# An attention kernel's division by the softmax sums: through DRAM and one product per batch, in place of transposes there and back

## The chip, the cores and the metric

The kernel runs on one core of a Trainium2 chip. Times are device microseconds (us) of that core from launch to end; lower is better. TensorE (PE in the profile) multiplies, VectorE (DVE), ScalarE (ACT) and GpSimd (POOL) work on whole tiles, and SyncE (SP) issues almost all transfers. Every engine takes its instructions in order and waits on semaphores.

## The reference

Shapes: x is 8 batches x 512 positions x 128 features, there are 16 heads of 8 features, and the hidden width of the gate is 384. All is float32.

```python
xn = layernorm(x)
Q, K, V = split(xn @ w_qkv)                 # 16 heads of 8
Q, K = rope(Q), rope(K)
attn = softmax(where(causal, Q @ K.T * 8 ** -0.5, -1e9))
s = (attn @ V).reshape(8, 512, 128) @ w_proj + b_proj
g = silu(ffn(xn))                           # gate, up, down with integer weights / 127
return x + s * g
```

The softmax divides by a sum per head and query. The kernel divides late: the exponentials go unnormalised into the product with V, a column of ones beside V gives the sum, and the quotient is taken of the result. That late division is what the change is about.

## The kernel before

**Stages.** Up to about 120 us the kernel normalises x, computes the gate of all batches (`gate_all`), the rotated Q and K (written to DRAM as three bf16 parts, `scratch`) and V (`v_all`). Then comes attention, the part that the change touches. For each batch b it has four steps, one for each group g of four heads. `attention_steps` (line 237) sets the same walk for every engine: two steps ahead, batches 0 and 1 written out, batches 2 to 6 in a loop, batch 7 written out, and three steps behind it (b = 8, g = 0 to 2) that finish what is late. So "step (b, 3)" is a place in the program on each of the five engines.

**One step on TensorE** (`step`, line 935) holds ten score tiles for the exponentials (`exp_tile`, line 855), five tiles of scores of the group two steps ahead, on which VectorE takes row maxima (`max_tile`, lines 874 and 878), the four products with V of the group one step behind (`values`, line 896) and a small transpose of the maxima (`transpose_shift`, line 907). The maxima go through GpSimd, which splits them in three bf16 parts (`shift_parts`, lines 399 to 405), that transpose, a copy by ScalarE into `mT`, and a transfer into rows of `QA` (line 310), which the next step's first `exp_tile` waits for (`shift_in`).

**One step on VectorE** is five row-maximum pieces t = 0 to 4 (`row_max`, lines 751 to 756) on two PSUM buffers, `m_ps0` and `m_ps1`: piece t waits for its `max_tile`, and `max_tile` t + 2 waits for piece t. Whatever else VectorE does stands between those pieces. ScalarE does ten exponentials and the copy of the maxima; GpSimd masks the diagonal blocks (line 431), and `values` waits for that.

**Three PSUM banks** take the exponential tiles in turn. `ITEMS` (line 180) lists what goes into them in order; an item waits until the one three places before has been emptied. Transposed sums ("sums"), the transpose back ("back") and the projection ("proj") are items of that ring too.

**The division before**, for batch b. The output of two groups (64 rows of values and 64 of sums, alternating by eight, `o_ps`) is copied to `OS` by ScalarE (`copy_o`, line 548) at the end of steps (b, 2) and (b + 1, 0). TensorE transposes `OS` in four 128 x 128 pieces (`transpose_sums`, line 916) in steps (b, 3) and (b + 1, 1). VectorE takes the reciprocal of the sums (line 727) and multiplies (line 730, `AN`, whose storage is `xnT`) after piece t = 2 of the same steps. In step (b + 1, 2) TensorE transposes `AN` back (`transpose_back`, line 923), ScalarE copies it to `AT` (line 571), and TensorE projects it at the end of the step (`project`, line 931, 32 products). VectorE adds the bias after t = 4 of that step (line 738, `sS`). GpSimd multiplies by the gate and adds x (`finish`, lines 441 and 444) at the end of step (b + 1, 3), and SP stores at the start of step (b + 2, 0). `OS`, `AT`, `sS` and `fo` lie in the storage of `ropc` and `rops`, and the profile shows them by those names.

**SyncE's queue**, in each step: four loads of `QA` and `KA` from `scratch` for the group three steps ahead (`load_aug`, line 298; they wait for the last exponential tile of the step before), then two transfers `QA<-mT`, and in step 0 the store.

Of the kernel before, what the change touches and what calls it, by code (L numbers as in the profile page):

```python
# [5 lines left out]
B, S, D = 8, 512, 128  # L6
# [46 lines left out]
def attn_ffn_block(nc, x, w_qkv, w_proj, b_proj, w_gate, w_up, w_down,  # L53
# [13 lines left out]
    with ctx:  # L67
# [3 lines left out]
        def sem(name):  # L71
# [34 lines left out]

        OS, AT, AN = ropc[:, 0, :], ropc[:, 1, :], xnT[:, :].rearrange("p (t d) -> p t d", t=TB)
# [35 lines left out]
            sem("shift_chain"), sem("msp_ready"), sem("mt_done"), sem("mt_copied"))  # L143
        tr_done, rl_ready, norm_ready, ant_done, at_copied = (
# [53 lines left out]
        def there(b, item):  # L198
            kind, g, k = item
            if kind == "exp":  # L200
                return exists(b, g)
            if kind == "shift":
                return exists(b, g + 1)
            if kind == "sums" and g == 3:
                return exists(b, g)
            return not isinstance(b, int) or 1 <= b <= B

        def emptied(b, item):
# [6 lines left out]
            if kind == "sums":  # L215
                return norm_ready, (b * 2 if g == 1 else b * 2 + 1)
            if kind == "back":
                return at_copied, b
            return s_ready, b
# [17 lines left out]
        def attention_steps(eng, step, tail=lambda: None):  # L237
# [12 lines left out]
            for g in range(3):  # L250
                step(B, g)
# [3 lines left out]
        def _(sp):  # L255
# [45 lines left out]
            def step(b, g):  # L301
                if not isinstance(b, int) or b >= 0:
                    load_aug(b, g + 3)
                if exists(b, g + 1):
# [12 lines left out]
                if g == 0 and (not isinstance(b, int) or b >= 2):  # L317
                    store(b - 2)

# [13 lines left out]
            store(B - 1)  # L333
# [4 lines left out]
        def _(pool):  # L338
# [74 lines left out]
            def step(b, g):  # L413
# [20 lines left out]
                if g == 3 and (not isinstance(b, int) or 1 <= b < B):  # L434
                    finish(b - 1)
# [15 lines left out]
        def _(act):  # L451
# [93 lines left out]
            def copy_o(b, half):  # L545
                wait(act, pv_done, b * (4 * NG) + 8 * half + 8)
                wait(act, tr_done, b * 2 + half)
                nc.scalar.activation(OS[:, :], bank[O_BANK][:, :], ACT.Copy).then_inc(o_copied, 1)

            def step(b, g):  # L550
                for k in range(TILES):
# [16 lines left out]
                    if k == 4 and g == 2 and (not isinstance(b, int) or b >= 1):  # L568
                        wait(act, ant_done, b)
                        wait(act, proj_done, b - 1)  # L570
                        nc.scalar.activation(AT[:, :], at("back", g), ACT.Copy).then_inc(at_copied, 1)
# [7 lines left out]
            attention_steps(act, step, tail)  # L579


        @block.vector
        def _(dve):
# [138 lines left out]
            def normalise(b, half):  # L722

                wait(dve, norm_ready, b * 2 + half)
                wait(dve, tr_done, b * 2 + half + 1)
                v = at("sums", 3 if half == 0 else 1).rearrange("p (t e w) -> p t e w", t=TB, w=2 * DH)
                nc.vector.reciprocal(rl[:, :, :], v[:, :, :, DH]).then_inc(rl_ready, 1)
                wait(dve, rl_ready, b * 2 + half + 1)
                wait(dve, ant_done, b)
# [4 lines left out]

            def projected(b):
                wait(dve, proj_done, b + 1)
                wait(dve, f_ready, b)
                nc.vector.tensor_tensor(sS[:, :, :], at("proj", 2).rearrange("p (t d) -> p t d", t=TB),  # L738
                                        bias[:, :].rearrange("p (o d) -> p o d", o=1).broadcast_to([P, TB, D]),
                                        ALU.add).then_inc(s_ready, 1)  # L740
# [19 lines left out]
            def step(b, g):  # L760
                later = not isinstance(b, int)
                for t in range(M_TILES):
                    if exists(b, g + 2):
                        row_max(b, g + 2, t)
                    if t == 2 and g == 1 and (later or b >= 1):
                        normalise(b - 1, 1)
                    if t == 2 and g == 3 and exists(b, g):
                        normalise(b, 0)
                    if t == 4 and g == 2 and (later or b >= 1):
                        projected(b - 1)  # L770
# [3 lines left out]
            wait(dve, s_ready, B)  # L774
            nc.vector.tensor_tensor(sS[:, :, :], sS[:, :, :], gate_all[:, NT - TB:NT, :], ALU.mult).then_inc(sg_ready, 1)
            dve.wait_ge(sg_ready, B)
            dve.wait_ge(out_written, 16 * (B - 1))
            nc.vector.tensor_tensor(fo[:, :, :], sS[:, :, :], x_all[:, NT - TB:NT, :], ALU.add).then_inc(f_ready, 1)
# [3 lines left out]
        def _(pe):  # L782
# [128 lines left out]
            def transpose_sums(b, g):  # L911
                halves = b * 2 + (1 if g == 3 else 0)
                wait(pe, o_copied, halves)
                wait_free(pe, b, "sums", g)
                for u in range(TB):
                    last = nc.tensor.transpose(at("sums", g)[:, u * P:(u + 1) * P], OS[:, u * P:(u + 1) * P], idf[:, :])  # L916
                last.then_inc(tr_done, 1)

            def transpose_back(b):
                wait(pe, norm_ready, b * 2)  # L920
                wait_free(pe, b, "back", 2)
# [102 lines left out]
```

## Time and profile before

| | |
|---|---|
| median of 3 runs | 358.78 us (358.72 to 360.02) |
| the profiled execution, its own time | 359.78 us |
| its span | 358.0 us |
| mean granted TensorE clock | 0.956 |
| HBM traffic | 16.27 MB read, 14.68 MB written |

The profile comes from one execution. Busy times count a matmul until its modelled end, so TensorE's busy share overstates how full it is; in the chain of waits the pieces follow each other without overlap, and durations on the chain are what a thing cost there. Starts of instructions that overlap on one engine give its real pitch. "SPq" is SyncE's queue: its pieces are the issue of a transfer, not the transfer.

### The profile page before, as it was taken

Reading aid. Unit: us, or ns where it says so; the run is one execution under the profiler, and the core shown is the slowest. Engines: PE = TensorE matmul, PEld = TensorE weight load, DVE = VectorE, ACT = ScalarE, POOL = GpSimd, SP = SyncE. Lnnn points to the kernel's source line nnn. Section 1 sums busy time; section 2 is a strip of 40 time slices with the busy share of each in tenths; the row PEclk is TensorE's granted clock in tenths of the full one; section 3 lists DMA queues with packets and bytes.
Section 4 is the critical chain, followed back from the end, with each engine's and each line's share of the span. In section 5 each row is a group of like instructions: output and inputs, shape, how many; then the busy total and the mean of one; then the engine's idle time right before and its main releaser. Section 6 shows DMA issues by size and latency. Waiting matters only on the chain.

```text
span 358.0 us, 11106 instructions
## 1 busy us (share of the span) xinstructions
PE 321.4 (90%) x3529; PEld 168.1 (47%) x3529; DVE 302.2 (84%) x430; ACT 260.6 (73%) x502; POOL 188.1 (53%) x350
## 2 busy tenths in 40 slices
PE   0878999999983879999999999999999999999882
PEld 0554666656661324444544535544543544544332
DVE  3899898888999959999999999999899899899112
ACT  1676766867641558898788887887887887888950
POOL 5124557575572424564584385385475466556550
PEclk9999999999997559999999999999999999999995
DMA  8700464554235431221141132123113113211002
GB/s 236 177 0 0 152 178 156 176 176 136 91 125 178 160 108 49 62 77 49 50 119 49 50 91 74 47 76 87 46 46 106 58 47 80 84 47 33 3 0 60
DMA packets 33391, 31.68 MB, mean 88 GB/s; under 512 B 5030, under 2 KB 26966, under 8 KB 33366
## 3 DMA queue, kind: packets, MB, share of 16 engines
q1 hardware_dynamic: 32790, 30.73, 28.4%
q10 hardware_dynamic: 576, 0.62, 0.6%
q8 instruction: 14, 0.23, 0.3%
q14 instruction: 11, 0.09, 0.1%
HBM read 16.27 MB, written 14.68 MB: 86 GB/s over the span
## 4 chain that ended last, share of the span: by engine, by line
PE 38%; issue 10%; DVE 10%; POOL 7%; ACT 3%; SPq 1%; DMA 1%; POOLq 1%; DVEq 0%; ACTq 0%
PE o_ps L896 13%; PE bank L855 9%; PE m_ps L878 7%; PE m_ps L874 4%; DVE rmax L751 3%; ACT PT L565 3%; POOL PT L431 3%; PE bank L931 2%; DVE rmax L753 1%; DVE rmax L754 1%; DVE xnT L730 1%; PE bank L923 1%; PE bank L916 1%; POOL rmid L401 1%; DMA KA<-scratch 1%
## 5 line engine op out<-in xcount | busy, mean ns | idle before, releaser
L565 ACT ACTIVATE PT<-bank 128x512 f32<-128x512 f32 x320 | 170.1, 600 | 31.4 <-PE bank L855 29.6
L431 POOL TENSOR_SCALAR_AFFINE_SELECT PT<-PT 128x512 f32<-128x512 f32 x128 | 79.3, 635 | 83.9 <-ACT PT L565 83.9
L855 PE MATMUL bank<-QA,KA 51*128 51x384 bf16 (+3 forms) x512 | 102.0, 307 | 1.9 <-DVE rops L738 0.5
L896 PE MATMUL o_ps<-PT,Vb 128*32 128x512 f32 (+3 forms) x1024 | 89.3, 445 | 0.2 <-POOL PT L431 0.2
L878 PE MATMUL m_ps<-KA,QA 48*128 48x384 bf16 (+3 forms) x512 | 82.0, 311 | 0.0
L751 DVE TENSOR_REDUCE rmax<-m_ps 128x2 f32<-128x1024 f32 x64 | 75.3, 1218 | 2.2 <-PE m_ps L878 2.0
L753 DVE TENSOR_REDUCE rmax<-m_ps 128x2 f32<-128x768 f32 x64 | 61.0, 954 | 9.8 <-PE m_ps L878 8.7
L874 PE MATMUL m_ps<-fall,pick 64*128 64x128 bf16 (+1 forms) x640 | 60.7, 214 | 8.9 <-DVE rmax L751 3.3
L371 POOL TENSOR_TENSOR PT<-PT 128x512 f32<-128x512 f32 x24 | 36.7, 1541 | 38.4 <-DVE PT L653 38.4
L855 PEld LDWEIGHTS bank<-QA,KA 51*128 51x128 bf16 x512 | 37.1, 96 | 39.5 <-ACT PT L565 13.5
L874 PEld LDWEIGHTS m_ps<-fall,pick 64*128 64x128 bf16 x640 | 31.3, 96 | 35.9 <-DVE rmax L756 12.4
L756 DVE TENSOR_REDUCE rmax<-m_ps 128x4 f32<-128x1024 f32 x32 | 39.0, 1217 | 1.3 <-PE m_ps L878 1.1
L878 PEld LDWEIGHTS m_ps<-KA,QA 48*128 48x128 bf16 x512 | 36.7, 98 | 0.0
L896 PEld LDWEIGHTS o_ps<-PT,Vb 128*32 128x32 f32 x1024 | 22.3, 108 | 26.6 <-issue 18.6
L754 DVE TENSOR_REDUCE rmax<-m_ps 128x2 f32<-128x256 f32 x64 | 26.6, 415 | 0.0
L802 PE MATMUL bank<-wdT,PT 128*128 128x128 f32 x192 | 23.5, 279 | 2.6 <-POOL PT L371 2.4
L802 PEld LDWEIGHTS bank<-wdT,PT 128*128 128x128 f32 x192 | 22.0, 192 | 4.4 <-POOL PT L371 2.6
L375 POOL TENSOR_TENSOR parts<-rest,parts 128x1024 f32 (+1 forms) x8 | 17.0, 2130 | 12.7 <-ACT parts L499 12.7
L541 ACT ACTIVATE mT<-bank 48x128 bf16<-48x128 bf16 x32 | 8.6, 270 | 16.7 <-PE bank L907 15.9
L738 DVE TENSOR_TENSOR rops<-bank,bias 128x512 f32<-128x512 f32 x8 | 5.5, 692 | 14.4 <-PE bank L931 14.4
L677 DVE TENSOR_TENSOR roped<-ropc,rops 128x1024 f32<-128x1024 f32 x8 | 17.1, 2133 | 0.7
L818 PE MATMUL m_ps<-xnT,wuT 128*128 128x512 f32 x32 | 16.4, 595 | 1.0 <-DVE rops L672 1.0
(97 smaller groups left out, 404.8 us busy)
## 6 DMA issues: line engine op xcount, KB each, us to landing
scratch<-parts SPq DMA_DIRECT2D x16, 384.0 KB, 3.1
QA<-scratch SPq DMA_DIRECT2D x64, 96.0 KB, 2.4
KA<-scratch SPq DMA_DIRECT2D x64, 96.0 KB, 2.5
scratch<-parts SPq DMA_DIRECT2D x16, 256.0 KB, 3.4
x_all<-in_x SPq DMA_DIRECT2D x4, 512.0 KB, 7.3
scratch<-parts SPq DMA_DIRECT2D x16, 128.0 KB, 2.7
out_y<-rops SPq DMA_DIRECT2D x8, 256.0 KB, 2.4
QA<-mT SPq DMA_DIRECT2D x64, 6.0 KB
```

Of the source, the lines that this page charges most:

```text
L371: nc.gpsimd.tensor_tensor(hT[:, c, :], t1[:, c, :], ups[:, c, :], ALU.mult).then_inc(h_ready, 1)
L431: nc.gpsimd.affine_select(out=blk, in_=blk, compare_op=ALU.is_ge, fill=0.0, base=0, pattern=[[0, GH], [1, P]], channel_multiplier=-1).then ...
L565: nc.scalar.activation(dst, src, ACT.Exp, scale=SCALE).then_inc(exp_done, 1)
L751: last = nc.vector.tensor_reduce(top[:, :, t, 3], src[:, :, :], AX.X, ALU.max)
L753: nc.vector.tensor_reduce(top[:, :, t - 2, 2], src[:, :, 0:384], AX.X, ALU.max)
L754: last = nc.vector.tensor_reduce(top[:, :, t - 2, 0], src[:, :, 384:512], AX.X, ALU.max)
L756: last = nc.vector.tensor_reduce(top[:, :, :, 1], src[:, :, :].rearrange("p r (h k) -> p r h k", h=2), AX.X, ALU.max)
L802: last = nc.tensor.matmul(bank[1][:, u * P:(u + 1) * P], hT[:, c, u * P:(u + 1) * P], wdT[:, c, :], start=(c == 0), stop=(c == HC - 1))
L855: last = nc.tensor.matmul(at("exp", g, k)[:, col:col + S - P * j], KA[at_row:at_row + rows, g, h // 2, P * j:P * (j + 1)], QA[at_row:at_ro ...
L874: nc.tensor.matmul(out, pick[rows, f, :], fall[rows, 0:out.shape[1], :], start=(f == 0), stop=False, skip_group_check=True)
L878: last = nc.tensor.matmul(dst[:, r, col:col + P * (i + 1)], QA[HALF * r:HALF * r + ROWS, slot, h, P * i:P * (i + 1)], KA[HALF * r:HALF * r ...
L896: last = nc.tensor.matmul(bank[O_BANK][32 * c:32 * c + 32, P * j:S], Vb[:, j, half, c, gl, :], PT[:, gg % 2, c, KEY_COL[j]:KEY_COL[j] + S ...
```

## The change

For batches 0 to 6 the division goes another way. New tiles are `FT` and `SU` (128 x 512), `LS` and `LR` (128 x 64), and two DRAM tensors, `stage` (2 x 128 x 512) and `rstage` (16 x 512).

- SP writes `OS` to `stage` (`stage_o`, 256 KB for each half): half 0 in step (b, 3), half 1 in step (b + 1, 1), behind the loads and ahead of the `QA<-mT` transfers of the step.
- Behind `QA<-mT` of step (b + 1, 1), SP waits for both and reads back: the sums as 128 x 64 into `LS`, the values as 128 x 512 into `FT`, with heads and features in the order of the projection (`move_o`).
- VectorE takes the reciprocal `LR` of `LS` (128 x 64) after piece t = 0 of step (b + 1, 2). SP writes it to `rstage` behind that step's `QA<-mT` (`stage_r`, 32 KB), and in step (b + 1, 3), behind the loads, reads it back into `SU`, each head's row eight times (`spread_r`, 256 KB).
- VectorE multiplies `FT` by `SU` into `AT` (128 x 512) after piece t = 2 of step (b + 1, 3).
- TensorE projects `AT` in step (b + 2, 0), behind `transpose_shift`, and VectorE adds the bias after t = 1 of that step. GpSimd's `finish` is at the end of step (b + 2, 0), and the store in step (b + 2, 1).

Batch 7 keeps transposes there and back, now in `m_ps0` and `m_ps1`, which no row maximum needs by then, the first four behind step (7, 3), the rest behind step (8, 0). The "sums" and "back" items leave the ring, and "proj" moves in it. ScalarE's copy to `AT` is gone for batches 0 to 6. Of the three steps behind the last batch one is left.

```diff
-                if k_ == 4 and g_ % 2 == 1:
-                    ITEMS.append(("sums", g_, 0))
-                if k_ == 4 and g_ == 2:
-                    ITEMS.append(("back", g_, 0))
-                if k_ == 9 and g_ == 2:
+                if k_ == 2 and g_ == 0:
                     ITEMS.append(("proj", g_, 0))
...
+                if g == 1 and moves:
+                    stage_o(b - 1, 1)
+                if g == 3 and moves:
+                    spread_r(b - 1)
+                if g == 3 and (not isinstance(b, int) or 0 <= b < B - 1):
+                    stage_o(b, 0)
...
+                if g == 1 and moves:
+                    move_o(b - 1)
+                if g == 2 and moves:
+                    stage_r(b - 1)
...
-                if g == 0 and (not isinstance(b, int) or b >= 2):
+                if g == 1 and (not isinstance(b, int) or 2 <= b < B):
                     store(b - 2)
+
+            def stage_o(b, half):
+                wait_apart(sp, o_copied, b * 2 + half + 1, wi_in, 48)
+                wait_apart(sp, moved, b * 32, wi_in, 48)
+                sp.dma_start(stage[half], OS).then_inc(staged, 16)
+
+            def move_o(b):
+                wait_apart(sp, staged, b * 32 + 32, wi_in, 48)
+                wait_apart(sp, divided, b, wi_in, 48)
+                rows = stage.rearrange("f (n k d) s -> k d (f n) s", k=2, d=DH)
+                sp.dma_start(LS[:, :], rows[1, 0].rearrange("h (c w) -> h c w", c=DH)).then_inc(moved, 16)
+                sp.dma_start(FT[:, :], rows[0].rearrange("d h s -> h d s")).then_inc(moved, 16)
+
+            def stage_r(b):
+                wait_apart(sp, inverted, b + 1, wi_in, 48)
+                wait_apart(sp, spread, b * 16, wi_in, 48)
+                sp.dma_start(rstage.rearrange("h (c w) -> (h c) w", c=DH), LR[:, :]).then_inc(r_staged, 16)
+
+            def spread_r(b):
+                wait_apart(sp, r_staged, b * 16 + 16, wi_in, 48)
+                wait_apart(sp, divided, b, wi_in, 48)
+                sp.dma_start(SU[:, :], rstage.rearrange("h (o s) -> h o s", o=1)
+                             .broadcast_to([H, DH, S])).then_inc(spread, 16)
...
-                if g == 3 and (not isinstance(b, int) or 1 <= b < B):
-                    finish(b - 1)
+                if g == 0 and (not isinstance(b, int) or b >= 2):
+                    finish(b - 2)
...
-                wait(act, tr_done, b * 2 + half)
+                if isinstance(b, int) and b == B - 1 and half == 1:
+                    wait(act, tr_done, 1)
+                else:
+                    wait(act, staged, b * 32 + 16 * half)
...
+            def invert_sums(b):
+                wait(dve, moved, b * 32 + 32)
+                nc.vector.reciprocal(LR[:, :], LS[:, :]).then_inc(inverted, 1)
+
+            def divide(b):
+                wait(dve, spread, b * 16 + 16)
+                wait(dve, proj_done, b)
+                nc.vector.tensor_tensor(AT[:, :], FT[:, :], SU[:, :], ALU.mult).then_inc(divided, 1)
...
+                    if t == 0 and g == 2 and (later or 1 <= b < B):
+                        invert_sums(b - 1)
+                    if t == 2 and g == 3 and (later or 1 <= b < B):
+                        divide(b - 1)
+                    if t == 1 and g == 0 and (later or b >= 2):
+                        wait(dve, f_ready, b - 2)
+                        projected(b - 2, at("proj", 0), sS[:, :, :])
...
+                if g == 0 and (not isinstance(b, int) or b >= 2):
+                    wait(pe, divided, b - 1)
+                    wait_free(pe, b, "proj", 0)
+                    project(b - 2, AT, at("proj", 0))
```

**VectorE, steps 2 and 3 of the loop.** Before, the bias (L738) stands behind the last maxima of step 2, and the reciprocal and product of half 0 (L727, L730) in step 3:

```order
L756 TENSOR_REDUCE rmax<-m_ps 128x4 [waits m_done]
L738 TENSOR_TENSOR rops<-bank,bias 128x512 [waits f_ready,proj_done]
...
L751 TENSOR_REDUCE rmax<-m_ps 128x2 [waits msp_ready]
...
L727 RECIPROCAL rl<-bank 128x32 [waits tr_done]
L730 TENSOR_TENSOR xnT<-bank,rl 128x4x64 [waits ant_done,rl_ready]
```

Now the first piece of step 2 is followed by the reciprocal of all sums, which waits for two transfers, and the third of step 3 by the product, which waits for another:

```order
L794 TENSOR_REDUCE rmax<-m_ps0 128x2 [waits msp_ready]
L37 ISA
L760 RECIPROCAL LR<-LS 128x64 [waits moved]
...
L797 TENSOR_REDUCE rmax<-m_ps1 128x2
L37 ISA
L765 TENSOR_TENSOR ropc<-FT,SU 128x512 [waits proj_done,spread]
```

Both new instructions stand ahead of row maxima; the bias now stands between t = 1 and t = 2 of step 0.

**TensorE, step 0 of the loop.** The transposes of steps 1, 2 and 3 are gone, and the projection stands here, between the transposed maxima and the fourth score tile, with a wait for the divided batch:

```order
L956 MATMUL bank<-idh,msp 32x128
L37 REGISTER_ALU [waits divided]
L963 MATMUL bank<-wp,ropc 32x128 [waits exp_done]
L963 MATMUL bank<-wp,ropc 32x128 x15
L37 REGISTER_ALU
L904 MATMUL bank<-QA,KA 128x512 [waits exp_done]
```

**SyncE, step 3 of the loop.** Before, the two `QA<-mT` follow the four loads, each of the other steps has the same six transfers, and step 0 the store besides:

```order
L298 DMA KA<-scratch 48x1024
L43 REGISTER_ALU
L310 DMA QA<-mT 3x8x128 [waits wi_in,e_done,mt_copied]
L310 DMA QA<-mT 3x8x128
```

Now two transfers of 256 KB and three more waits stand between the loads and `QA<-mT`:

```order
L296 DMA KA<-scratch 48x1024
L43 REGISTER_ALU
L349 DMA SU<-rstage 128x1x512 [waits wi_in,divided,r_staged]
L43 ISA
L43 REGISTER_ALU [waits o_copied,wi_in]
L332 DMA stage<-ropc 128x512 [waits moved,wi_in]
L43 REGISTER_ALU
L315 DMA QA<-mT 3x8x128 [waits wi_in,e_done,mt_copied]
L315 DMA QA<-mT 3x8x128
```

The loads of step 3 keep their place, and `QA<-mT` has moved behind what the division needs.

## Rows read from the trace of the kernel before

**Rows 1.** The page: busy time, share of the span, instructions.

```profile
PE 321.4 (90%) x3529; PEld 168.1 (47%) x3529; DVE 302.2 (84%) x430; ACT 260.6 (73%) x502; POOL 188.1 (53%) x350
```

**Rows 2.** Busy time by stretch: PE, PEld, DVE, ACT, POOL, granted clock, DMA.

```profile
226.57:254.47 27.90, 27.35 (x397) 13.42 (x392) 25.93 (x34) 23.41 (x48) 16.34 (x39) 1.00 0.23 68
...
310.20:338.57 28.37, 27.28 (x386) 12.68 (x378) 19.92 (x27) 24.18 (x49) 17.06 (x41) 1.00 0.14 40
```

**Rows 3.** The chain of waits from 226 to 256: start, us, what.

```profile
226.57 0.87 PE bank L931 x32
...
243.97 0.59 PE bank L916 x4
...
250.78 0.59 PE bank L923 x4
```

**Rows 4.** Timeline of TensorE: start, us, instruction, idle before it and releaser.

```profile
234.11 0.23 PE L874 MATMUL m_ps<-fall,pick 64*128 64x64 bf16 x4
...
240.32 0.23 PE L874 MATMUL m_ps<-fall,pick 64*128 64x64 bf16 x4
...
243.02 0.23 PE L907 MATMUL bank<-idh,msp 128*32 128x128 bf16 x2 [0.45 <-POOL msp L405]
```

**Rows 5.** Timeline of VectorE over the same stretch.

```profile
227.51 0.69 DVE L738 TENSOR_TENSOR rops<-bank,bias 128x512 f32<-128x512 f32 x1 [0.69 <-PE bank L931]
...
231.59 0.35 DVE L727 RECIPROCAL rl<-bank 128x32 f32<-128x32 f32 x1
...
232.31 0.95 DVE L753 TENSOR_REDUCE rmax<-m_ps 128x2 f32<-128x768 f32 x1
...
234.70 2.36 DVE L751 TENSOR_REDUCE rmax<-m_ps 128x2 f32<-128x1024 f32 x2
...
240.90 2.36 DVE L751 TENSOR_REDUCE rmax<-m_ps 128x2 f32<-128x1024 f32 x2
243.95 0.96 DVE L753 TENSOR_REDUCE rmax<-m_ps 128x2 f32<-128x768 f32 x1 [0.69 <-PE m_ps L878]
```

**Rows 6.** Two lines of VectorE: shortest, median, longest in ns, starts, forms.

```profile
L624 DVE RECIPROCAL rstd<-rstd x2: 193/244/294, 9.4 to 29.7; 128x8 f32<-128x8 f32 x1, 128x24 f32<-128x24 f32 x1
...
L778 DVE TENSOR_TENSOR rops<-rops,x_all x1: 693/693/693, 354.6 to 354.6; 128x512 f32<-128x512 f32 x1
```

**Rows 7.** Timeline of SyncE's queue: the issues of transfers in steps 3, 1, 2.

```profile
226.02 0.33 SPq L298 DMA_DIRECT2D QA<-scratch  x1
...
227.54 0.32 SPq L298 DMA_DIRECT2D KA<-scratch  x1
230.16 1.50 SPq L310 DMA_DIRECT2D QA<-mT  x2
...
243.85 1.52 SPq L310 DMA_DIRECT2D QA<-mT  x2
247.20 0.33 SPq L298 DMA_DIRECT2D QA<-scratch  x1
```

**Rows 8.** From issue to landing: first loads (L298), then writes to scratch (L285).

```profile
DMA to landing us min/median/max: 2.0/2.4/3.2
...
DMA to landing us min/median/max: 2.6/2.8/4.0
```

**Rows 9.** Two lines with two SBUF inputs in the stage before attention.

```profile
L371 POOL TENSOR_TENSOR PT<-PT x24: 1264/1272/2252, 16.8 to 102.0; 128x512 f32<-128x512 f32 x24
...
L677 DVE TENSOR_TENSOR roped<-ropc,rops x8: 1225/2326/2372, 28.6 to 105.8; 128x1024 f32<-128x1024 f32 x8
```

**Rows 10.** The chain of waits at the end, from 330 to 358.

```profile
337.66 0.92 PE bank L931 x32
...
338.60 0.70 DVE rops L738
...
344.49 1.22 POOL PT L431 x2
```

More of the change, by code:

```diff
@@ L203, in there @@
                 return exists(b, g + 1)
-            if kind == "sums" and g == 3:
-                return exists(b, g)
-            return not isinstance(b, int) or 1 <= b <= B
+            return not isinstance(b, int) or 2 <= b <= B
         def emptied(b, item):
@@ L214, in emptied @@
                 return mt_copied, b * NG + g + 2
[L215 to L219, printed above, removed]
+            return s_ready, b - 1
         def wait_free(eng, b, kind, g, k=0):
@@ L249, in attention_steps @@
                 step(B - 1, g)
-            for g in range(3):
-                step(B, g)
+            step(B, 0)
         @block.sync
@@ L303, in step @@
                     load_aug(b, g + 3)
+                moves = not isinstance(b, int) or 1 <= b < B
+                if g == 1 and moves:
[4 more added lines that the diff above has]
+                    stage_o(b, 0)
                 if exists(b, g + 1):
@@ L567, in step @@
                         copy_shift(b, g + 1)
[L568 to L571, printed above, removed]
                 if isinstance(b, int) and b == -1 and g == 3:
@@ L764, in step @@
                         row_max(b, g + 2, t)
[L765 to L770, printed above, removed]
-            attention_steps(dve, step, tail)
[L774 to L778, printed above, removed]
+                    if t == 0 and g == 2 and (later or 1 <= b < B):
[5 more added lines that the diff above has]
+                        projected(b - 2, at("proj", 0), sS[:, :, :])
+                if g == 3 and not later and b == B - 1:
+                    normalise_last(0)
+            attention_steps(dve, step, tail)
+            normalise_last(1)
+            dve.wait_ge(divided, B - 1)
+            s_last, f_last = (t[:, :].rearrange("p (t d) -> p t d", t=TB) for t in (SU, FT))
+            projected(B - 1, m_ps[1][:, 1, :], s_last)
+            dve.wait_ge(s_ready, B)
+            nc.vector.tensor_tensor(s_last, s_last, gate_all[:, NT - TB:NT, :], ALU.mult).then_inc(sg_last, 1)
+            dve.wait_ge(sg_last, 1)
+            nc.vector.tensor_tensor(f_last, s_last, x_all[:, NT - TB:NT, :], ALU.add).then_inc(last_ready, 1)
         @block.tensor
@@ L909, in transpose_shift, with project, transpose_sums_last, transpose_back_last @@
                 last.then_inc(mt_done, 1)
[L911 to L921, printed above, removed]
-                for u in range(TB):
-                    last = nc.tensor.transpose(at("back", 2)[:, u * P:(u + 1) * P], AN[:, u, :], idf[:, :])
-                last.then_inc(ant_done, 1)
-            def project(b):
-                wait(pe, at_copied, b)
-                wait_free(pe, b, "proj", 2)
+            def project(b, src, dst):
                 for u in range(TB):
                     for c in range(TB):
-                        last = nc.tensor.matmul(at("proj", 2)[32 * c:32 * c + 32, u * P:(u + 1) * P],
-                                                AT[:, u * P + 32 * c:u * P + 32 * c + 32], wp[:, :], start=True, stop=True)
+                        last = nc.tensor.matmul(dst[32 * c:32 * c + 32, u * P:(u + 1) * P],
+                                                src[:, u * P + 32 * c:u * P + 32 * c + 32], wp[:, :], start=True, stop=True)
                 last.then_inc(proj_done, 1)
+            def transpose_sums_last(half):
+                pe.wait_ge(o_copied, 2 * B - 1 + half)
+                pe.wait_ge(red_done, B * NG * M_TILES)
+                for u in range(TB):
+                    last = nc.tensor.transpose(m_ps[0][:, half, u * P:(u + 1) * P], OS[:, u * P:(u + 1) * P], idf[:, :])
+                last.then_inc(tr_done, 1)
+            def transpose_back_last():
+                pe.wait_ge(norm_ready, 2)
+                for u in range(TB):
+                    last = nc.tensor.transpose(m_ps[1][:, 0, u * P:(u + 1) * P], AN[:, u, :], idf[:, :])
+                last.then_inc(ant_done, 1)
             def step(b, g):
@@ L966, in step @@
                 values(b, g - 1, 3)
-                if g == 2 and (not isinstance(b, int) or b >= 1):
-                    project(b)
+                if g == 3 and isinstance(b, int) and b == B - 1:
+                    transpose_sums_last(0)
             pe.wait_ge(k_roped, 3 * B)
```

43 lines of the change are left out of this document (26 added, 17 removed).

## The prediction

> **What bounds the kernel now.** I read the page's busy shares first. TensorE has 90% of the span and VectorE 84% [rows 1], so neither share alone names the bound. The busy time by stretch says more. In one loop period of batch work, from one projection to the next, VectorE is busy for 25.93 of 27.90 us, ScalarE for 23.41 and TensorE for 27.35 [rows 2]. TensorE's figure counts matmuls to their modelled ends. The chain of waits takes it apart: it runs through TensorE for most of the period, and the division's parts are in it one after another: a projection of 0.87 us, four transposes of the sums for 0.59, four transposes back for 0.59 [rows 3]. So TensorE is nearly full and VectorE is about as full. ScalarE has over 4 us to spare and does not count here.
>
> To split the period I take step 0 as a plain step, because it holds none of the division's work. Its first maximum tile starts at 234.11 and the next step's at 240.32 [rows 4], so TensorE needs **6.21 us for a plain step**. VectorE starts the same two steps at 234.70 and 240.90 [rows 5], which is 6.20 us. The two engines pace each other through two PSUM buffers. Four plain steps are 24.84 us, and 27.90 - 24.84 = **3.06 us of a period are what the division and its neighbours cost**.
>
> Of these 3.06 us: 0.87 for the projection; 3 x 0.59 = 1.77 for transposes in steps 1, 2 and 3 (the two of the sums have one length); and 0.45 in step 1, where TensorE waits for GpSimd's parts of the maxima [rows 4]. That is 3.09, so the account closes. The last of these hangs together with `finish`: two products of GpSimd at the end of step 3 push its masks and parts of the following steps back. VectorE then waits 0.69 us in step 1 [rows 5].
>
> **The change part by part.**
>
> Removed from TensorE: the 1.77 us of transposes per period. Removed from VectorE: reciprocal and product of each half. They start at 231.59 and the next maximum at 232.31 [rows 5], so 0.72 us each, 1.44 per period. ScalarE's copy goes and costs nothing, for ScalarE has room.
>
> `finish` moves from the end of step 3 to the end of step 0. There no copy of V and no early mask follows it, since step 1 starts its masks late. I expect the 0.45 us wait to go.
>
> The projection moves from the end of step 2 to step 0, with the same 0.87 us. VectorE's bias of 0.69 us follows it, and before it VectorE waited 0.69 us for TensorE [rows 5]. In step 0 it stands behind t = 1 and waits again, since TensorE must put 32 products between the maximum tiles. I take the whole as TensorE's 0.87 us, with VectorE's part beside it, as in the account above.
>
> Added on VectorE: one reciprocal of 128 x 64. By the two sizes shown, 193 ns for 8 columns and 294 for 24 [rows 6], a column is 6.3 ns and 64 columns are about 0.55 us (an estimate from these rows). One product of 128 x 512 from two SBUF tensors takes 0.69 us [rows 6]. As instructions overlap by some 0.08 us, I count 0.5 and 0.62, 1.12 in sum, against the 1.44 removed. VectorE's own work falls by only 0.3 us: 25.93 - 0.32 = 25.6.
>
> How these meet: TensorE alone would need 24.84 + 0.87 = 25.71 us, VectorE alone 25.6. Both floors are about 25.7, a gain of 2.2. But the additions lie in different steps. A plain step occupies both engines and gives no room for an addition on either. The likely sum is 24.84 + 0.87 (step 0, TensorE) + 0.5 (step 2, VectorE) + 0.62 (step 3, VectorE) = **26.8 us, a gain of 1.1 per period**. With the additions wholly absorbed the gain is 2.2.
>
> Added waits. `invert_sums` waits on VectorE for `FT` and `LS`, and row maxima are queued behind it; TensorE's maximum tiles wait for these two pieces later. In step 1 SP is done with `QA<-mT` at 245.37, and the loads of step 2 begin at 247.20 [rows 7]. Without the transpose in step 1 the second comes about 0.6 earlier, at 246.6. Two issues at about 0.5 us each put the start of `FT` at 246.0 and its landing, with a load's 2.4 us [rows 8], at 248.4. VectorE, before, began step 2 about 1 us behind the loads and needs 1.2 for t = 0, so it asks at 246.6 + 2.2 = 248.8. The wait is about zero; with a landing of 3.2 us it is 0.4, with 4.0 it is 1.2.
>
> `divide` waits for `SU`. In step 3 the loads are issued from 226.02 to 227.86 [rows 7], then `SU` at about 2.1 us behind the step's start, landing at 4.5 to 5.3. VectorE asked at 231.59 [rows 5], 5.6 behind; without projection and bias ahead of it, about 4.6. So the wait is 0 to 0.7 us. Ahead of it lies `rstage`: issued behind step 2's `QA<-mT`, it has some 3.3 us until SP reaches `SU`, against 2.8 for a write, 4.0 at worst [rows 8]. Queued behind SP's wait are the second `stage` write and `QA<-mT`. The latter came at 230.16, 4.1 behind the start, now at about 3.2, and SP is ready at 3.1, so that costs nothing unless `rstage` is late. The transfers themselves add about 1.1 MB to a period whose DMA engines are busy 0.23 of the time [rows 2]; I cost that at nothing beyond the landings' upper ends.
>
> Between no wait and 1.9 us for both I take zero in the sum, nearest to the median landings, and keep the rest for the range.
>
> Here the trace also shows something that speaks against the new product. L677 on VectorE, with two SBUF inputs, takes 1.23 us at its shortest and 2.33 as a rule, and L371 on GpSimd 1.27 as a rule but up to 2.25 [rows 9]; in that stage both engines work on SBUF side by side. The Trainium skill, in "GPSIMD Engine Reference", section 8 "Key points", says that GpSimd's SBUF interfaces are shared with VectorE and are contended when a VectorE instruction has two SBUF inputs; the trace agrees. The removed product read PSUM and one SBUF tensor; the new one reads two from SBUF. A mask of GpSimd in its way, 0.61 us each by the pair at 344.49 [rows 10], could stretch it to about 1.3. That would be another 0.6 x 7 = 4.2 us.
>
> **The sum.** Seven batches go the new way. Six periods gain 1.1, 6.6 together. The last stretch (28.37 us [rows 2]) is different, because VectorE is idle for much of it. There the projection of 0.92, the bias of 0.70 behind it [rows 10] and two sets of transposes leave the chain, about 2.8 in all; the projection and the first transposes of the last batch, 1.5, come in ahead of the last products with V, partly under the wait for the masks at 344.49 [rows 10]. I take 1.0. Together **7.6 us**. The last batch's own chain keeps its length. The profiled execution took 359.78 us, so 352.2 by that; on the median of 358.78 it is **351.2 us**.
>
> **The rivals.** (1) *Absorbed.* The additions of one engine fall into the slack that the other's leave, and a period comes to the floor of 25.7. Gain 2.2 x 6 + 1.5 = 14.7, time 344. For it: the account has no idle time beyond what was removed. Against: in a plain step both engines run level. (2) *Small waits and sharing.* The two new waits cost 0.3 each or the product is stretched by a mask, 0.6 a period: gain 0.5 x 6 + 0.8 = 3.8, time 355. (3) *No change.* Waits of 1.1 a period in sum give all of it back: 358.8. (4) *Slower: the DRAM round trips end last.* Four transfers in a row must fit between fixed places in the program. If each lands at 4.0 us, `invert_sums` waits 1.2 and `divide`, behind a late `rstage` too, 1.7: 2.9 - 1.1 = 1.8 a period, 12 us, time 371. The point from which it decides is 1.1 us of waiting in a period. For it: slack is near zero at both places. Against: the loads' median is 2.4 and the store to DRAM of the same size does not stand in the chain. (5) *The change does not shorten TensorE,* because other waits (ScalarE's exponentials) take the transposes' place: ScalarE's 23.4 of 27.9 leaves 4 us, so I give it little; it would read as (3).
>
> **How the numbers follow.** Forecast (348 to 353.5) 0.40; rival 1 0.15; rival 2 0.20; rivals 3 and 5 0.12; rival 4 0.13. About 0.5%, 1.8 us, is what a measurement can tell from no change, so faster means under 357. Faster holds 0.40 + 0.15 + 0.20 = 0.75 and a little of (3): 0.76. Same 0.11, slower 0.13. The range reaches from 344 (rival 1) to 359.5 (rival 3) and leaves out rival 4 and a little below.
>
> **What the profile after would show.** A period from one projection to the next of about 26.8 us. No waits over 0.3 us of VectorE for `LS<-stage` or `SU<-rstage`. TensorE's wait for GpSimd's parts in step 1 gone. Steps 2 and 3 longer than a plain step by the reciprocal and the product, step 0 by 0.87. The product at 0.69 us, not 1.3. Waits of VectorE for either transfer of 1 us or more, or of TensorE for `QA<-mT`, would make it wrong.

## The result and the profile after

The changed kernel takes **361.96 us** (median of 5, 361.31 to 363.11) against 359.84 of the kernel before in the same runs. The ratio is 1.0061, 95% interval 1.0038 to 1.0084: slower by a little over half a per cent. 351.2 with a range of 344.0 to 359.5 was forecast. The profiled execution took 362.0 us, with a span of 359.5 against 358.0. A few executions are over 1% slower than the others of the same kernel, at a lower mean clock; ratios and intervals leave them out.

The page's busy times, which answer to [rows 1]:

```profile
PE 314.8 (88%) x3445; PEld 161.5 (45%) x3445; DVE 300.1 (83%) x416; ACT 255.4 (71%) x495; POOL 188.7 (52%) x350
```

TensorE has 6.6 us less work and VectorE 2.1 less, so the work left as intended, and the span still grew. What filled the place stands in the page's chain of waits:

```profile
PE 29%; DMA 11%; DVE 10%; SPq 8%; issue 6%; POOL 3%; ACT 2%; DVEq 0%; POOLq 0%; ACTq 0%
PE o_ps L945 12%; PE bank L904 7%; DMA SU<-rstage 6%; PE m_ps L927 5%; DMA FT<-stage 5%; SPq L296 3%; PE m_ps L923 3%; DVE rmax L794 3%; DVE rmax L799 2%; SPq L315 2%; PE bank L963 2%; DVE rmax L796 2%; ACT PT L602 2%; DVE rops L769 1%; SPq L338 1%
```

Two transfers that did not exist before now have 6% and 5% of the chain. One period of the chain after, start and us, where it leaves the engines and goes through SyncE's queue:

```profile
221.57 3.25 DMA FT<-stage
...
224.84 0.06 DVE LR L760
...
231.21 3.38 DMA SU<-rstage
...
234.61 0.05 DVE ropc L765
```

VectorE's timeline around them (start, us, instruction, idle before it and what ended that), where [rows 5] showed back-to-back maxima:

```profile
224.84 0.55 DVE L760 RECIPROCAL LR<-LS 128x64 f32<-128x64 f32 x1 [0.64 <-DMA FT<-stage]
...
234.61 0.69 DVE L765 TENSOR_TENSOR ropc<-FT,SU 128x512 f32<-128x512 f32 x1 [0.72 <-DMA SU<-rstage]
...
240.41 0.69 DVE L769 TENSOR_TENSOR rops<-bank,bias 128x512 f32<-128x512 f32 x1 [0.51 <-PE bank L963]
```

And TensorE's, which pays for the second of these waits at the start of the next step, since its maximum tile waits for the delayed piece:

```profile
236.64 0.23 PE L923 MATMUL m_ps<-fall,pick 64*128 64x64 bf16 x4 [0.84 <-DVE rmax L797]
```

Where does the time go by stretch? I take the start of each step's first maximum tile in TensorE's timeline (the rows of L874 before and L923 after with 64x64), as I did for a plain step in the prediction.

| stretch, by these starts | before | after | difference |
|---|---|---|---|
| up to step (1, 2) | 164.03 | 161.70 | -2.33 |
| (1, 2) to (3, 1) | 48.42 | 54.60 | **+6.18** |
| (3, 1) to (7, 1), four periods | 111.43 | 111.83 | +0.40 |
| (7, 1) to the end of the span | 34.12 | 31.37 | -2.75 |

The four regular periods are level. The loss is in the second stretch. It has seven steps, the long ones (2, 3 and 0) twice and the shortened step 1 once, and at the step lengths of the regular periods, shown in a table below, these seven alone make it some 1.5 us longer than before. The rest comes from two places where more was lost. In the first stretch, 1.0 of the 2.33 us lies in steps (0, 0) and (0, 1), which hold nothing of the division: there TensorE's granted clock reached full speed at about 133.5 us, and in the kernel before at about 135.6.

In the second stretch the wait for `SU` is at its longest, 1.85 us, for this one transfer took 4.97 us from issue to landing (in the chain of waits, then in VectorE's timeline):

```profile
170.01 4.97 DMA SU<-rstage
```

```profile
175.01 0.69 DVE L765 TENSOR_TENSOR ropc<-FT,SU 128x512 f32<-128x512 f32 x1 [1.85 <-DMA SU<-rstage]
```

TensorE stood idle for 2.01 us before 177.03, and then its granted clock fell. Busy time by stretch (PE, PEld, DVE, ACT, POOL, clock, DMA share, GB/s):

```profile
174.00:176.00 2.00, 1.02 (x20) 0.38 (x16) 0.99 (x2) 1.29 (x3) 1.56 (x2) 1.00 0.28 50
176.00:178.00 2.00, 0.73 (x8) 0.33 (x8) 2.00 (x4) 0.18 (x1) 0.19 (x1) 0.98 0.49 159
178.00:180.00 2.00, 1.91 (x11) 0.44 (x15) 2.00 (x3) 1.50 (x3) 1.39 (x6) 0.50 0.00 0
180.00:182.00 2.00, 2.00 (x42) 1.26 (x34) 0.29 (x1) 0.27 (x1) 0.50 (x3) 0.66 0.00 0
```

For some 3 us TensorE ran at the lower of its two levels (0.50 of 2.4 GHz), and step (2, 0) took 9.19 us. The same happened once more a period later: a wait for `SU` of 1.01 us, TensorE idle for 1.13, the clock at 0.50 from about 208.5 to 212, and step (3, 0) took 9.31. In the later periods, with TensorE idle for 0.5 to 0.9 us at this place, the clock stayed up and step 0 took 7.70. So the two falls of the clock cost about 3.1 us together, and longer waits the rest, about 1.6.

How long the transfers take from issue to landing (min/median/max), first `FT<-stage`, then `SU<-rstage`, then `rstage<-LR`:

```profile
DMA to landing us min/median/max: 3.2/3.3/3.4
...
DMA to landing us min/median/max: 3.0/3.4/5.0
...
DMA to landing us min/median/max: 1.5/1.5/1.5
```

The loads that I took as the measure took 2.4 [rows 8]. They are of 96 KB each; these two are of 256 KB, and the page of the kernel before already had a size of that kind:

```profile
QA<-scratch SPq DMA_DIRECT2D x64, 96.0 KB, 2.4
scratch<-parts SPq DMA_DIRECT2D x16, 256.0 KB, 3.4
```

### The profile page after: what moved, and what is told of

Same layout as the page of the kernel before. It is cut to its first block, busy times and chain, and to the rows that moved or that the text cites. A ratio compares the mean times of both kernels' runs of the same rounds, so it can differ in the third digit from the quotient of the medians.

```text
span 359.5 us, 11011 instructions
## 1 busy us (share of the span) xinstructions
PE 314.8 (88%) x3445; PEld 161.5 (45%) x3445; DVE 300.1 (83%) x416; ACT 255.4 (71%) x495; POOL 188.7 (52%) x350
## 4 chain that ended last, share of the span: by engine, by line
PE 29%; DMA 11%; DVE 10%; SPq 8%; issue 6%; POOL 3%; ACT 2%; DVEq 0%; POOLq 0%; ACTq 0%
PE o_ps L945 12%; PE bank L904 7%; DMA SU<-rstage 6%; PE m_ps L927 5%; DMA FT<-stage 5%; SPq L296 3%; PE m_ps L923 3%; DVE rmax L794 3%; DVE rmax L799 2%; SPq L315 2%; PE bank L963 2%; DVE rmax L796 2%; ACT PT L602 2%; DVE rops L769 1%; SPq L338 1%
## 5 line engine op out<-in xcount | busy, mean ns | idle before, releaser
L602 ACT ACTIVATE PT<-bank 128x512 f32<-128x512 f32 x320 | 168.3, 602 | 37.7 <-PE bank L904 35.6
L904 PE MATMUL bank<-QA,KA 51*128 51x384 bf16 (+3 forms) x512 | 99.6, 305 | 2.0 <-DVE rops L769 1.1
L945 PE MATMUL o_ps<-PT,Vb 128*32 128x512 f32 (+3 forms) x1024 | 91.2, 452 | 0.2 <-ACT ropc L585 0.2
L927 PE MATMUL m_ps<-KA,QA 48*128 48x384 bf16 (+3 forms) x512 | 78.7, 312 | 0.0
L923 PE MATMUL m_ps<-fall,pick 64*128 64x128 bf16 (+1 forms) x640 | 57.3, 215 | 21.4 <-DVE rmax L794 8.4
L904 PEld LDWEIGHTS bank<-QA,KA 51*128 51x128 bf16 x512 | 38.5, 95 | 36.0 <-ACT PT L602 24.2
L923 PEld LDWEIGHTS m_ps<-fall,pick 64*128 64x128 bf16 x640 | 28.9, 96 | 51.4 <-issue 17.3
L927 PEld LDWEIGHTS m_ps<-KA,QA 48*128 48x128 bf16 x512 | 33.8, 98 | 0.0
L867 PE MATMUL m_ps<-xnT,wuT 128*128 128x512 f32 x32 | 17.3, 625 | 1.0 <-DVE rops L708 1.0
L864 PE MATMUL m_ps<-xnT,wgT 128*128 128x512 f32 x32 | 16.5, 598 | 0.0
```

Of the source, the lines that this page charges most:

```text
L602: nc.scalar.activation(dst, src, ACT.Exp, scale=SCALE).then_inc(exp_done, 1)
L904: last = nc.tensor.matmul(at("exp", g, k)[:, col:col + S - P * j], KA[at_row:at_row + rows, g, h // 2, P * j:P * (j + 1)], QA[at_row:at_ro ...
L923: nc.tensor.matmul(out, pick[rows, f, :], fall[rows, 0:out.shape[1], :], start=(f == 0), stop=False, skip_group_check=True)
L927: last = nc.tensor.matmul(dst[:, r, col:col + P * (i + 1)], QA[HALF * r:HALF * r + ROWS, slot, h, P * i:P * (i + 1)], KA[HALF * r:HALF * r ...
L945: last = nc.tensor.matmul(bank[O_BANK][32 * c:32 * c + 32, P * j:S], Vb[:, j, half, c, gl, :], PT[:, gg % 2, c, KEY_COL[j]:KEY_COL[j] + S ...
```

## The experiments

Theory W: VectorE's two waits for transfers, each ahead of row maxima, hold back both engines, and where a wait is long the clock falls too. Theory C: the 1.1 MB more per batch and SyncE's longer queue cost time by themselves, whoever waits. Theory V: what was added on VectorE fills what TensorE gave up. Each experiment was timed beside the kernel before.

**The waits, one at a time and together.** The reciprocal moves behind one more row maximum, the product behind two more. No transfer and no work is taken away.

```diff
-                    if t == 0 and g == 2 and (later or 1 <= b < B):
+                    if t == 1 and g == 2 and (later or 1 <= b < B):
                         invert_sums(b - 1)
-                    if t == 2 and g == 3 and (later or 1 <= b < B):
+                    if t == 4 and g == 3 and (later or 1 <= b < B):
                         divide(b - 1)
```

First edit alone:

> The changed kernel with VectorE's reciprocal one row maximum later (after t = 1 of step 2 instead of t = 0). Theory W (waits): VectorE's wait for FT<-stage, 0.6 to 0.8 us in each of six periods and 1.76 in the last, goes, and SyncE needs the reciprocal only behind QA<-mT, so nothing later moves: 357.5 to 358.5 us. Theory C (traffic): the added transfers slow the loads and the queue whatever waits for them: 361 to 362. Theory V (work): VectorE's added instructions themselves fill it: 361 to 362.

Second alone:

> The changed kernel with VectorE's product after the last row maximum of step 3 (t = 4 instead of t = 2). Theory W: the wait for SU<-rstage (0.4 to 1.9 us before a row maximum) goes, and with it the two places where TensorE stood idle 2 us and its clock then fell to the lower level (6.9 us lost over those two periods by the step times): 353 to 355 us, no granted clock below 0.9 after 140 us. Theory C or V: 361 to 362, the clock dips stay.

Both:

> Both moves together: reciprocal after t = 1 of step 2, product after t = 4 of step 3; same transfers, same instructions. Theory W: no wait of VectorE for a transfer in the loop, a period of 26.7 to 27.0 us, 350 to 352.5 us in all, faster than the kernel before. Theory C: 360 to 362 with the loads' landing times above those of before. Theory V: 360 to 362 with VectorE busy without gaps.

| kernel | median us | ratio to before (95%) | steps 0, 1, 2, 3 of a regular period | period |
|---|---|---|---|---|
| before | 358.8 to 359.8 | 1 | 6.20, 7.36, 7.57, 6.74 | 27.9 |
| after | 361.96 | 1.0061 (1.0038 to 1.0084) | 7.71, 6.09, 7.27, 6.67 to 7.06 | 27.7 to 28.1 |
| reciprocal moved | 356.5 | 0.9928 (0.9899 to 0.9957) | 7.71, 6.09, 6.19, 6.95 | 26.9 |
| product moved | 353.94 | 0.9861 (0.9835 to 0.9887) | 7.70, 6.09, 7.32 to 7.62, 6.09 | 27.1 to 27.5 |
| both moved | 347.76 | **0.9680 (0.9654 to 0.9706)** | 7.69, 6.10, 6.18, 6.21 | 26.2 |

Two changed numbers in VectorE's order are worth 14 us against the changed kernel and turn a loss of 0.6% into a gain of 3.2%. Each edit takes the excess out of its own step and leaves most of the other's: step 2 from 7.27 to 6.19 by the reciprocal, step 3 to 6.09 by the product. With the product moved step (2, 0) took 7.70 and (3, 0) 7.70: both dips of the clock are gone. With the reciprocal alone moved the dip stayed in (3, 0), 9.27, behind 2.52 us without work on TensorE; in (2, 0) the clock stayed up, though TensorE had been idle for 1.15 us, as long as before a fall in the changed kernel:

```profile
175.73 0.23 PE L923 MATMUL m_ps<-fall,pick 64*128 64x64 bf16 x4 [1.15 <-DVE rmax L797]
```

So the length of a gap alone does not say whether the clock falls. In the kernel with both moves step (3, 0) still took 8.94; the reason is below. C and V, which expected 360 or more for both moves together, fall as explanations of the loss. W gave the right direction for each; the product alone came as it said, the reciprocal alone (356.5 against 357.5 to 358.5) and the two together (347.8 against 350 to 352.5) gained more.

**No waits at all, and no transfers at all.** Reciprocal and product stand where the change put them, but read tiles that are always there. In the first kernel all transfers are issued (`rstage` is written from the cosine tile); in the second none of the added ones is, and ScalarE's copy no longer waits for `stage`.

```diff
-                wait(dve, moved, b * 32 + 32)
-                nc.vector.reciprocal(LR[:, :], LS[:, :]).then_inc(inverted, 1)
+                nc.vector.reciprocal(LR[:, :], cosT[:, 0:S // DH]).then_inc(inverted, 1)
...
-                wait(dve, spread, b * 16 + 16)
                 wait(dve, proj_done, b)
-                nc.vector.tensor_tensor(AT[:, :], FT[:, :], SU[:, :], ALU.mult).then_inc(divided, 1)
+                nc.vector.tensor_tensor(AT[:, :], cosT[:, :], sinT[:, :], ALU.mult).then_inc(divided, 1)
```

> The changed kernel where reciprocal and product stand where they stood but work on the cosine and sine tiles, so that they wait for no transfer; all transfers are still issued. Left out: the division itself (its results are of other data). Theory W: a period of about 26.8 us, 350 to 352.5 us in all, like both moves together. Theory C: 360 to 362, since the traffic is the same. Theory V: 360 to 362, since the instructions are the same.

> The kernel of the no-wait run (reciprocal and product at their places on the cosine and sine tiles), now without any of the added transfers. Left out: the division itself and the trip of values and sums through DRAM. If the added 1.1 MB per batch and SyncE's longer queue cost nothing beyond the waits: the same as the no-wait run, 349.5 to 351. If traffic costs too: 1 us or more a period less, 341 to 344.

Measured: 350.34 us with the transfers (0.9742, 0.9720 to 0.9765) and 349.68 without (0.9717, 0.9693 to 0.9740). In the regular periods the steps agree to 0.02 us: 7.72, 6.10, 6.50 and 6.20 with, 7.70, 6.09, 6.50 and 6.19 without, 26.5 in both. So **1.1 MB more per batch costs nothing there**, though over the period from (3, 1) to (4, 1) the DMA engines are busy 0.40 of the time with the transfers and 0.27 without. In all they cost some 1 us by the medians, with intervals that overlap. The queue did cost something once in the profiled execution with the transfers (354.89 us, the other 349.39): `QA<-mT` came late, TensorE waited 1.24 us, and step (3, 0) took 8.50 against 7.70. Of the 5.5 us between the two spans, 4.1 lie behind the start of step (7, 1), where TensorE ran at 0.50 from 327 to 340 us. C is out but for the queue and that 1 us. V is bounded too: the reciprocal at its place, without a wait, makes step 2 0.3 us longer than where it stands behind t = 1 (6.50 against 6.18), and the product at its place adds nothing (6.20). The rest of the excess in steps 2 and 3, about 0.8 and 0.5 to 0.9 us, was waiting. Both times lie within what was expected if only the waits cost.

**The wait for SU by its place in SyncE's queue.** VectorE's order is left as the change has it, and `SU<-rstage` is issued ahead of the four loads of step 3.

```diff
+                moves = not isinstance(b, int) or 1 <= b < B
+                if g == 3 and moves:
+                    spread_r(b - 1)
                 if not isinstance(b, int) or b >= 0:
                     load_aug(b, g + 3)
```

> The changed kernel with one edit in SyncE's queue: SU<-rstage is issued ahead of the four loads of step 3 instead of behind them, some 2 us earlier; VectorE's order is that of the changed kernel, product after t = 2. Theory W: the wait for SU goes without any move on VectorE, and the two dips of the clock with it: 353 to 355.5 us, like the move of the product. If the wait came from the transfer's own length or from traffic rather than its place, the landing grows and 358 or more remains.

Measured 355.03 us (0.9877, 0.9857 to 0.9898), against 353.94 for the moved product. Step 3 takes 6.20 in the regular periods, as W says. The landing did grow a little, to a median of 3.7, but the issue comes 2 us earlier. So the place of `SU` behind four loads, with its 3.4 us of landing, made the wait, and it can be mended in SyncE's order as well as in VectorE's. One wait of 0.45 us was left, and in that period TensorE waited for a late `QA<-mT` (1.11 us), the clock fell and step (3, 0) took 10.01.

**The product beside GpSimd.** Between t = 2 and t = 4 lies t = 3. The reciprocal stays behind t = 1.

> Reciprocal after t = 1, product after t = 3 (not 4) of step 3. With t = 4 the product lies beside GpSimd's first cast of the maxima, which then took 0.64 us instead of 0.20, and TensorE waited 0.25 us for the parts. If the two share SBUF there, the cast is back at 0.20 with t = 3; the wait for SU should be 0 to 0.3, since t = 3 ends 1.2 us behind t = 2. 347 to 349 us; step 3 about 6.2 to 6.4.

GpSimd's first cast of the maxima (shortest, median, longest in ns), with the product after t = 4 (both moves):

```profile
L433 POOL CAST msp<-rmax x32: 193/196/642, 114.3 to 321.6; 128x16 bf16<-128x16 f32 x32
```

and after t = 3:

```profile
L433 POOL CAST msp<-rmax x32: 197/198/204, 114.3 to 324.5; 128x16 bf16<-128x16 f32 x32
```

The stretched casts are gone with the overlap. In the Trainium skill, "GPSIMD Engine Reference", section 8 "Key points", GpSimd and VectorE share SBUF interfaces, with contention for VectorE instructions with two SBUF inputs; this pair of runs agrees, with 0.45 us on one cast; the product itself took 0.80 us beside the cast and 0.68 without. But the kernel was not faster for it: 350.24 us (0.9733, 0.9698 to 0.9767) against the 347 to 349 expected, with step 0 at 7.85 and a period of 26.3. The edit does two things at once: the product stands ahead of the last row maximum again, and TensorE waits 0.52 us for that maximum at the start of the next step, where with t = 4 it waited 0.25 us for the parts. One wait for `SU` of 0.94 us came back too, and `QA<-mT` was late by 1.68 us in step (3, 0). So the stretch of the cast is shown, and what it costs the kernel by itself is not. In the changed kernel itself the product took 691 to 693 ns but for one of 1065, so it was not stretched where it stood.

**The projection's place.** With both moves, step 0 is the one long step left.

```diff
-                if k_ == 2 and g_ == 0:
+                if k_ == 4 and g_ == 0:
                     ITEMS.append(("proj", g_, 0))
...
+                exp_tile(b, g, 3)
+                max_tile(b, g + 2, 2)
+                exp_tile(b, g, 4)
                 if g == 0 and (not isinstance(b, int) or b >= 2):
                     wait(pe, divided, b - 1)
                     wait_free(pe, b, "proj", 0)
                     project(b - 2, AT, at("proj", 0))
-
-                exp_tile(b, g, 3)
-                max_tile(b, g + 2, 2)
-                exp_tile(b, g, 4)
...
-                    if t == 1 and g == 0 and (later or b >= 2):
+                    if t == 2 and g == 0 and (later or b >= 2):
```

> Both moves, and in step 0 the projection two score tiles and a maximum tile later (behind exp_tile 4), the bias after t = 2. With both moves step 0 still took 7.69 us where a plain step takes 6.2: 0.87 to 1.0 for the projection and about 0.6 more. If that 0.6 is VectorE waiting for the projection ahead of a maximum that is ready (0.23 us, then the bias, while TensorE waits 0.15 for it), step 0 falls to 7.1 to 7.3 us and the kernel to 345 to 346 us. If it is the work of both engines itself, step 0 stays at 7.6 to 7.7 and the time at 347 to 348.

Measured 347.73 us (0.9660, 0.9624 to 0.9696), not told apart from both moves alone. Step 0 fell by 0.2 us to 7.50, between the two values expected (7.1 to 7.3, or 7.6 to 7.7): VectorE's wait for the projection is gone in the regular periods, and step 0 still takes 1.3 us more than a plain step. Of that 1.0 is the projection in the chain and 0.25 TensorE's wait for GpSimd's parts. The single runs spread from 345.9 to 350.1, and the profiled one, the longest, shows one cause. SyncE's queue, start and us of each issue:

```profile
195.99 1.68 SPq L296 DMA_DIRECT2D QA<-scratch  x1
197.85 0.32 SPq L296 DMA_DIRECT2D KA<-scratch  x1
198.40 0.60 SPq L349 DMA_DIRECT2D SU<-rstage  x1
199.32 0.36 SPq L332 DMA_DIRECT2D stage<-ropc  x1
199.92 1.52 SPq L315 DMA_DIRECT2D QA<-mT  x2
```

TensorE's timeline and the granted clock behind it:

```profile
203.57 0.47 PE L904 MATMUL bank<-QA,KA 51*128 51x512 bf16 x2 [1.57 <-DMA QA<-mT]
```

```profile
202.00:204.00 2.00, 0.43 (x9) 0.35 (x9) 1.94 (x3) 0.00 (x0) 1.57 (x6) 1.00 0.29 82
204.00:206.00 2.00, 2.00 (x16) 0.38 (x12) 1.23 (x1) 1.58 (x3) 1.03 (x3) 0.52 0.41 122
206.00:208.00 2.00, 2.00 (x29) 1.02 (x27) 0.20 (x1) 0.98 (x3) 0.00 (x0) 0.63 0.00 0
```

One issue of SyncE took 1.68 us instead of 0.33. `QA<-mT` stands behind it and behind two transfers of 256 KB, and it came too late. The clock fell again, and step (3, 0) took 10.26 us. The kernel with both moves had the same wait there, 1.68 us, behind an issue of 1.52; its clock stayed up, and step (3, 0) took 8.94. The kernel without the added transfers had such an issue too, of 1.50 us, and with little behind it in the queue TensorE did not wait. Why one issue near that point is slow was not tried.

**A version that beats both.** The write of the first half to `stage` goes behind `QA<-mT` in step 3.

```diff
-                if g == 3 and (not isinstance(b, int) or 0 <= b < B - 1):
-                    stage_o(b, 0)
                 if exists(b, g + 1):
...
+                if g == 3 and (not isinstance(b, int) or 0 <= b < B - 1):
+                    stage_o(b, 0)
                 if g == 1 and moves:
                     move_o(b - 1)
```

> The kernel with both moves and the late projection, and in step 3 the write of the first half to stage behind the two QA<-mT transfers instead of ahead. In that kernel SyncE once took 1.7 us over one issue, QA<-mT came late, TensorE waited 1.57 us and its clock fell: one step of 10.3 us instead of 7.5. If the place of QA<-mT behind what the division needs is what makes that cost, no wait for QA<-mT above 0.5 us, no such step, 344 to 346 us. If the long issue alone does it, the same as before the edit, 347 to 348.

Measured **345.62 us** (345.00 to 346.35), ratio 0.9625 (0.9605 to 0.9645): 3.75% faster than the kernel before and 16 us below the changed one. Step (3, 0) takes 7.50, no wait of TensorE for `QA<-mT` is left among the rows of its waits, and the five runs lie within 1.4 us. But the longest issue of the profiled execution near that point (`SU<-rstage`, at 197.42) took 1.08 us, not 1.5 or more. So that the edit would take up a long issue is not shown; it goes with the steadier time, and its gain on the median over the kernel without it lies within both intervals.

## Why the prediction was wrong

**The account of the kernel before held.** With the transposes, the wait for GpSimd's parts and the old place of the projection gone, steps 1, 2 and 3 can run at 6.1 to 6.2 us: they do with both moves. The floor of 25.7 us for a period was nearly reached by the versions with both moves (26.0 to 26.2).

**The step that failed** is the one on the added waits: "Between no wait and 1.9 us for both I take zero in the sum, nearest to the median landings". The landings were those of loads of 96 KB, 2.4 us; `FT` and `SU`, of 256 KB, land after 3.3 and 3.4. Each wait comes out of that: 0.9 and 1.0 us later than I had it, against 0.61 to 0.79 us of waiting measured for `FT` up to the last period and 0.39 to 0.77 for `SU` in the last four regular ones. The rest of that step was right: in step (3, 3) `SU` was issued 2.1 us behind the first load, as forecast, and VectorE asked 4.7 behind it, against 4.6. The rows before held the hint: the writes to `scratch`, of 128 to 384 KB, took 2.6 to 4.0 [rows 8]. I used them for `rstage`, the one small transfer of 32 KB, which took 1.5.

**What I left out of the price of a wait** is the clock. I counted a wait at its own length. In two periods the wait for `SU` was 1.85 and 1.01 us, TensorE idled 2.0 and 1.1 us, and at the lower level step 0 took 1.5 and 1.6 us more than the later ones. That is half of the 6.2 us that the second stretch lost. It is not what kept the kernel from gaining: the regular periods, without any fall of the clock, did not gain either. At the ends the clock helped the changed kernel by 1.0 and 0.85 us in the profiled executions, so by an estimate from these four numbers (359.5 - 3.1 + 1.9 = 358.3 against 358.0) it would have been level at an equal clock.

**Rival 4 had the mechanism,** with a chance of 0.13: round trips that end last at both places. Its size was too large, 1.8 us a period and 371 in all; the regular periods lose 0.1, and what is lost beyond them is two longer waits and the clock. Its point of decision, 1.1 us of waiting in a period, fits: with 1.1 to 1.4 us of waits the regular periods came out level within 0.25 us. Rival 3, waits of 1.1 a period in sum and no change, described the regular periods best.

**Step by step:** the reciprocal took 0.55 us and the product 0.69, as said, and neither counts beside the waits: without them both additions together cost 0.3 us, not 1.12. The waits cost a little more than their length even at full clock: a period took 26.5 us with both instructions in place and no waits, and 27.7 to 28.1 with 1.1 to 1.4 of waiting. The projection was too cheap: step 0 takes 7.7, not 7.1, with or without transfers and waits. I had VectorE's part beside TensorE's 0.87; in the rows of step (4, 0) VectorE waits 0.51 for the projection and then adds the bias for 0.69, and the chain runs through both engines one after the other, with 0.99 for the projection and 0.70 for the bias. Two score tiles further on the same work costs 0.2 less; the rest of the 0.6 was not taken apart by a run. The wait for GpSimd's parts in step 1 is gone (6.09, from 7.36), as said. The added traffic cost no step of the regular periods, as said; SyncE's order does cost, where `QA<-mT` comes late. The stretch of the product by GpSimd (my 4.2 us) did not come, as the product stood where nothing stretched it. The last stretch gained 2.75 us, not 1.0. Some 0.85 of it is the clock again: the last projection took 1.97 us at the lower level before and 1.12 at the full one after. The chain's rows at the end, after:

```profile
347.50 0.88 PE bank L963 x32
...
352.03 0.67 PE m_ps L978 x4
353.37 1.12 PE m_ps L963 x32
```

Had I taken 3.3 us for both landings, the waits would have come to about 0.5 (249.3 against 248.8) and 0.8 (5.4 against 4.6); 26.8 + 1.3 is 28.1, near the 27.7 to 28.1 of the regular periods. Part of that would be luck, for in the 26.8 the additions on VectorE, 0.8 too dear, stand against a step 0 that is 0.6 too cheap.

## What to carry to other kernels

When work leaves a full engine by way of DRAM, price each trip by transfers of its own size, and put the instruction that waits for it as late in its engine's order as the next consumer allows: one piece later for one and two for the other were worth 14 us here, with the same instructions and the same traffic. A wait in front of work that feeds the matmul engine costs more than its length if that engine's clock falls, as it did twice here for 1.5 us each. In a transfer queue, what the next step needs goes ahead of what can wait.

## What the runs showed that I had not expected

- In mid-kernel TensorE's clock fell to half for 3 us or so behind gaps of 2.01 and 1.13 us (the changed kernel), 2.52 (reciprocal moved), 1.68 (product after t = 3) and 1.57 (the late projection). It stayed up behind gaps of 1.15 (reciprocal moved), 1.25 (product moved) and 1.68 (both moved), and behind all of 1.00 and less in the changed kernel. The runs do not show what decides between them.
- 1.1 MB more per batch, with a DMA share of 0.40 against 0.27 in one regular period, changed no step of the regular periods.
- Single issues on SyncE's queue took 1.5 to 1.7 us instead of 0.3 to 0.6, once or twice in seven of the eleven profiled executions (counted from 136 us on), and with little room behind them one such issue and the fall of the clock behind it cost 2.8 us.
